# Depthwise convolution as 64x64 diagonal products in the four quarters of the array

**Profile.** The page is one execution under the profiler, slowest core; times in us unless marked ns, Lnnn a source line. Parts: engine busy times, 40 slices in busy tenths (PEclk is TensorE's granted clock), DMA queues, the critical chain, the costliest instruction groups (busy, mean ns, idle before and its releaser), DMA issues.

```text
span 4377.1 us, 40667 instructions; the slowest of 8 cores (4351.5 to 4377.1 us)
## 1 busy us (share of the span) xinstructions
PE 2883.3 (66%) x12366; PEld 1059.1 (24%) x12366; DVE 2014.6 (46%) x3440; ACT 1842.0 (42%) x2123; POOL 52.0 (1%) x94
## 2 busy tenths in 40 slices
PE   0000387888885633878888856389969992857767
PEld 0000132222221212322222212133323330323323
DVE  1443443446556653434465556534444442443343
ACT  0113233888784332348887843212212221442231
POOL 0000000000000000000000000000000001000000
PEclk9999998999897766989998977689979995878888
DMA  7887200000000331000000003411111115222322
GB/s 206 288 279 244 65 30 8 1 5 3 5 3 3 128 106 60 29 8 3 3 3 5 3 3 128 164 53 49 49 63 49 49 49 164 82 77 96 114 99 72
DMA packets 129472, 311.57 MB, mean 71 GB/s; under 512 B 31783, under 2 KB 72807, under 8 KB 125164
## 3 DMA queue, kind: packets, MB, share of 16 engines
q1 hardware_dynamic: 114478, 235.54, 16.2%
q0 software_dynamic: 14784, 73.44, 5.1%
HBM read 206.16 MB, written 98.60 MB: 70 GB/s over the span
## 4 chain that ended last, share of the span: by engine, by line
PE 51%; DVE 18%; ACT 10%; DMA 10%; issue 7%; SPq 1%; DVEq 1%; POOL 1%; ACTq 0%; POOLq 0%
PE sc L566 8%; PE accA L591 7%; PE p L727 6%; PE pwx L689 6%; PE accB L595 5%; PE pw L622 4%; ACT hsb L1315 3%; PE pq L514 3%; PE pv L528 3%; PE pk L521 3%; PE pib L606 2%; DMA wstg<-w2t 2%; PE pcx L703 2%; ACT q L1351 2%; DMA ring<-hs_sp 2%
## 5 line engine op out<-in xcount | busy, mean ns | idle before, releaser
L1219 ACT ACTIVATE ptil<-sc,negM 128x1024 bf16<-128x1024 f32 x1024 | 1043.3, 1149 | 216.0 <-PE sc L568 215.7
L727 PE MATMUL p<-w2q,ring 128*128 128x512 bf16 x2048 | 462.0, 389 | 187.2 <-DVE outt L1149 162.4
L689 PE MATMUL pwx<-xqd,w1q 128*128 128x512 bf16 x2048 | 466.0, 381 | 37.1 <-DVE hsc L1119 37.1
L595 PE MATMUL accB<-ptil,vres 128*65 128x512 bf16 x1024 | 399.8, 390 | 57.7 <-DVE tmpB L946 57.7
L566 PE MATMUL sc<-qres,kres 64*128 64x512 bf16 x1024 | 397.4, 388 | 52.3 <-ACT ptil L1219 5.3
L591 PE MATMUL accA<-ptil,vres 128*65 128x512 bf16 x1024 | 426.5, 416 | 0.9 <-ACT ptil L1219 0.8
L568 PE MATMUL sc<-qres,kres 64*128 64x512 bf16 x1024 | 408.8, 400 | 0.0
L1315 ACT ACTIVATE hsb<-pcx,convb_s 128x512 bf16<-128x512 f32 x256 | 166.6, 685 | 526.4 <-PE pcx L703 513.9
L727 PEld LDWEIGHTS p<-w2q,ring 128*128 128x128 bf16 x2048 | 203.5, 100 | 448.4 <-issue 220.3
L1119 DVE TENSOR_TENSOR hsc<-pwx,c1f 128x512 bf16<-128x512 f32 x256 | 171.8, 692 | 219.4 <-PE pwx L689 219.4
L689 PEld LDWEIGHTS pwx<-xqd,w1q 128*128 128x128 bf16 x2048 | 196.7, 98 | 298.7 <-issue 73.7
(11 more groups left out here) (183 smaller groups left out, 3309.9 us busy)
## 6 DMA issues: line engine op xcount, KB each, us to landing
hs_sp<-hsb SPq DMA_DIRECT2D x64, 512.0 KB, 2.6
ring<-hs_sp SPq DMA_DIRECT2D x8, 4096.0 KB, 16.1
wstg<-w1t SPq DMA_DIRECT2D x8, 2048.0 KB, 9.8
wstg<-w1t POOLq DMA_DIRECT2D x8, 2048.0 KB, 10.9
wstg<-w2t POOLq DMA_DIRECT2D x8, 2048.0 KB, 12.8
wstg<-w2t SPq DMA_DIRECT2D x8, 2048.0 KB, 10.3
xra<-x SPq DMA_DIRECT2D x32, 512.0 KB, 3.8
xrb<-x SPq DMA_DIRECT2D x32, 512.0 KB, 4.9
```

What stands on the lines that cost most here:

```text
L595: te.matmul(k.accB[:], V[:, 65:130], P[:, 512:1024], start=(kt == 0), stop=(kt == NKT - 1)).then_inc(q["av_mm"], 1)
L689: mm = te.matmul(k.pwx[j % 2][:], k.w1q[:, kc * DH + c * 128:kc * DH + (c + 1) * 128], k.xqd[:, kc * T + j * 512:kc * T + (j + 1) * 512], ...
L727: mm = te.matmul(k.p2[half][:, hh * 512:(hh + 1) * 512], k.ring[idx % 2][:, base:base + 128], k.w2q[:, c * H + hh * 512:c * H + (hh + 1) * ...
L1219: a.activation(k.ptil[g % 3][:], k.sc[g % 2][:], AF.Exp, bias=k.negM[:, p:p + 1], scale=1.0).then_inc(q["ex"], 1)
```

**Starting point.**

| what | value |
|---|---|
| three runs | 4376.85, 4379.25, 4401.36 us, median 4379.25 |
| profiled execution: span of the slowest core | 4377.1 us (all cores 4351.5 to 4377.1) |
| busy share of the span, PE / DVE / ACT | 66% / 46% / 42% |
| first feed-forward stage, from the first convolution matmul to the last | 2878.9 to 3621.5 us |
| PE busy, granted clock in 2900 to 3100 us | 181.55 of 200 us, 1.00 |
| projection `pwx` L689, PE, in 2878 to 3622 us | 450.3 us busy, 1989 matmuls |
| convolution `pcx` L703, PE | 189.6 us busy, 768 matmuls; 38.3 us waiting for `hsb` |
| SiLU `hsb` L1315, ACT | 685 ns each, 256 |
| maximum L1081 and minimum L1082, DVE | 1225 and 1218 ns each |
| eviction `hsc` L1119, DVE | 692 ns each |

**Computes.**

```python
h = bit_linear(x, w1)                              # 1024 -> 4096
h = depthwise_conv1d(h.transpose(0, 2, 1), conv_w, conv_b)   # 3 taps over time, per channel
h = h.transpose(0, 2, 1)
h = jax.nn.silu(h)
return bit_linear(h, w2)                           # 4096 -> 1024
```

**Modification.** The convolution works on two channel tiles at a time. Each 128x128 diagonal product becomes two 64x64 ones, placed by `tile_position` so that the four quarters of the array hold the lower and upper half of the channels of the two tiles. The results of the same half of both tiles share a PSUM bank, so a tile of `hsb` now holds 64 channels of each of the two tiles; bias and second-layer weights are put in that order on the host. There are four `hsc`, two `hsb` and four `pcx` buffers; the row of `s2` moves into the bank of `pbc1`. TensorE projects tiles 2g+2 and 2g+3 before the convolution of the pair g, and VectorE evicts both of them before its four maximum and minimum updates for the pair g.

```diff
+CHANNELS = np.arange(DH).reshape(HC // 2, 2, 2, 64).transpose(0, 2, 1, 3).reshape(DH)
...
-    k.diag = sb(st, "diag", [128, 3 * HC * 128], BF16)
+    k.diag = sb(st, "diag", [128, 3 * HC * 64], BF16)
     k.c1f = sb(st, "c1f", [128, T])
     k.crow = sb(st, "crow", [1, T])
-    k.hsc = [sb(st, f"hsc{i}", [128, T + 2], BF16) for i in range(2)]
-    k.hsb = sb(st, "hsb", [128, T], BF16)
+    k.hsc = [sb(st, f"hsc{i}", [128, T + 2], BF16) for i in range(4)]
+    k.hsb = [sb(st, f"hsb{i}", [128, T], BF16) for i in range(2)]
     k.macc = sb(st, "macc", [128, T], BF16)
     k.mincc = sb(st, "mincc", [128, T], BF16)
     k.s2row = sb(st, "s2row", [1, T])
     k.pwx = [ps(st, f"pwx{i}", [128, 512]) for i in range(2)]
-    k.pcx = [ps(st, f"pcx{i}", [128, 512]) for i in range(2)]
+    k.pcx = [ps(st, f"pcx{i}", [128, 512]) for i in range(4)]
     k.pam = ps(st, "pam", [128, 256])
-    k.prow = ps(st, "prow", [1, 512])
     k.pbc1 = ps(st, "pbc1", [128, 512])
...
-            sy.wait_ge(q["silu"], ((s * HC + c) + 1) * NT512)
-            sy.dma_start(k.hs_sp[s, c], k.hsb[:]).then_inc(q["hs_st"], 16)
+            sy.wait_ge(q["silu"], ((s * HC + c) // 2 + 1) * 2 * NT512 - 1 + c % 2)
+            sy.dma_start(k.hs_sp[s, c], k.hsb[c % 2][:]).then_inc(q["hs_st"][c % 2], 16)
...
         tensor_w1(te, k, s, 0)
-        for c in range(HC):
-            if c + 1 < HC:
-                tensor_w1(te, k, s, c + 1)
-            tensor_conv(te, k, s, c)
+        tensor_w1(te, k, s, 1)
+        for g in range(HC // 2):
+            if g + 1 < HC // 2:
+                tensor_w1(te, k, s, 2 * g + 2)
+                tensor_w1(te, k, s, 2 * g + 3)
+            tensor_conv(te, k, s, g)
...
-def tensor_conv(te, k, s, c):
-    q = k.sem
+def tensor_conv(te, k, s, g):
+    q = k.sem
+    G = s * HC // 2 + g
+    te.wait_ge(q["h_ev"], (G + 1) * 2 * NT512)
     for j in range(NT512):
-        n = (s * HC + c) * NT512 + j
-        te.wait_ge(q["h_ev"], (s * HC + c + 1) * NT512)
+        n = G * NT512 + j
         if n >= 2:
-            te.wait_ge(q["silu"], n - 1)
+            te.wait_ge(q["silu"], 2 * (n - 1))
         for tap in range(3):
-            mm = te.matmul(k.pcx[j % 2][:],
-                           k.diag[:, (c * 3 + tap) * 128:(c * 3 + tap + 1) * 128],
-                           k.hsc[c % 2][:, tap + j * 512:tap + j * 512 + 512],
-                           start=(tap == 0), stop=(tap == 2))
+            for half in range(2):
+                for side in range(2):
+                    c = 2 * g + side
+                    rows = slice(half * 64, half * 64 + 64)
+                    mm = te.matmul(
+                        k.pcx[(j % 2) * 2 + half][side * 64:side * 64 + 64, :],
+                        k.diag[rows, (c * 3 + tap) * 64:(c * 3 + tap + 1) * 64],
+                        k.hsc[c % 4][rows, tap + j * 512:tap + j * 512 + 512],
+                        start=(tap == 0), stop=(tap == 2), tile_position=(half * 64, side * 64))
         mm.then_inc(q["cv_mm"], 1)
 
 
...
     for i in range(3 * HC):
-        v.tensor_scalar(k.diag[:, i * 128:(i + 1) * 128], k.ident[:], k.convw_s[:, i:i + 1],
-                        None, op0=OP.mult)
-    for i in range(2):
+        v.tensor_scalar(k.diag[0:64, i * 64:(i + 1) * 64], k.ident[0:64, 0:64],
+                        k.convw_s[0:64, i:i + 1], None, op0=OP.mult)
+        v.tensor_scalar(k.diag[64:128, i * 64:(i + 1) * 64], k.ident[64:128, 64:128],
+                        k.convw_s[64:128, i:i + 1], None, op0=OP.mult)
+    for i in range(4):
         v.memset(k.hsc[i][:, 0:1], 0.0)
         ins = v.memset(k.hsc[i][:, T + 1:T + 2], 0.0)
...
         vector_h(v, k, s, 0)
-        for c in range(HC):
-            if c + 1 < HC:
-                vector_h(v, k, s, c + 1)
-            n = s * HC + c
-            v.wait_ge(q["silu"], (n + 1) * NT512)
-            if c == 0:
-                v.wait_ge(q["minit"], s + 1)
-            else:
-                v.wait_ge(q["mm_done"], 2 * n)
-            v.tensor_tensor(k.macc[:], k.macc[:], k.hsb[:], op=OP.max).then_inc(q["mm_done"], 1)
-            v.tensor_tensor(k.mincc[:], k.mincc[:], k.hsb[:], op=OP.min).then_inc(q["mm_done"], 1)
+        vector_h(v, k, s, 1)
+        for g in range(HC // 2):
+            if g + 1 < HC // 2:
+                vector_h(v, k, s, 2 * g + 2)
+                vector_h(v, k, s, 2 * g + 3)
+            for half in range(2):
+                n = s * HC + 2 * g + half
+                v.wait_ge(q["silu"], (n // 2 + 1) * 2 * NT512 - 1 + half)
+                if n == s * HC:
+                    v.wait_ge(q["minit"], s + 1)
+                else:
+                    v.wait_ge(q["mm_done"], 2 * n)
+                v.tensor_tensor(k.macc[:], k.macc[:], k.hsb[half][:], op=OP.max
+                                ).then_inc(q["mm_done"], 1)
+                v.tensor_tensor(k.mincc[:], k.mincc[:], k.hsb[half][:], op=OP.min
+                                ).then_inc(q["mm_done"], 1)
...
-        if s * HC + c >= 2:
-            v.wait_ge(q["cv_mm"], (s * HC + c - 1) * NT512)
-        v.tensor_tensor(k.hsc[c % 2][:, 1 + j * 512:1 + (j + 1) * 512], k.pwx[j % 2][:],
+        if s * HC + c >= 4:
+            v.wait_ge(q["cv_mm"], ((s * HC + c) // 2 - 1) * NT512)
+        v.tensor_tensor(k.hsc[c % 4][:, 1 + j * 512:1 + (j + 1) * 512], k.pwx[j % 2][:],
                         k.c1f[:, j * 512:(j + 1) * 512], op=OP.mult).then_inc(q["h_ev"], 1)
 
 
...
-        for c in range(HC):
+        for g in range(HC // 2):
+            G = s * HC // 2 + g
             for j in range(NT512):
-                n = (s * HC + c) * NT512 + j
-                a.wait_ge(q["cv_mm"], n + 1)
-                if j == 0 and s * HC + c > 0:
-                    a.wait_ge(q["hs_st"], 16 * (s * HC + c))
-                    a.wait_ge(q["mm_done"], 2 * (s * HC + c))
-                a.activation(k.hsb[:, j * 512:(j + 1) * 512], k.pcx[j % 2][:], AF.Silu,
-                             bias=k.convb_s[:, c:c + 1], scale=1.0).then_inc(q["silu"], 1)
+                a.wait_ge(q["cv_mm"], G * NT512 + j + 1)
+                for half in range(2):
+                    if j == 0 and G > 0:
+                        a.wait_ge(q["hs_st"][half], 16 * G)
+                        a.wait_ge(q["mm_done"], 2 * (2 * G - 1 + half))
+                    a.activation(k.hsb[half][:, j * 512:(j + 1) * 512],
+                                 k.pcx[(j % 2) * 2 + half][:], AF.Silu,
+                                 bias=k.convb_s[:, 2 * g + half:2 * g + half + 1], scale=1.0
+                                 ).then_inc(q["silu"], 1)
 
 
...
-        cb=np.ascontiguousarray(arr("ffn_conv_b").reshape(HC, 128).T),
-        w2t=np.ascontiguousarray(arr("ffn_w2").T),
+        cb=np.ascontiguousarray(arr("ffn_conv_b")[CHANNELS].reshape(HC, 128).T),
+        w2t=np.ascontiguousarray(arr("ffn_w2").T[CHANNELS]),
```

More of the change, by code:

```diff
@@ L204, in declare @@
         diag_ok c1_bc c1_cp minit h_mm h_ev cv_mm silu mm_done am_tp am_red s2_ok s2_tp s2_row s2_st
-        hs_st w1_ld xqd_ld crow_ld
+        w1_ld xqd_ld crow_ld
         w2_ld srow0 srow1 sb_mm sb_cp qmul qrnd qsub o_neg o_mm o_var o_std o_mb o_ln o_add
@@ L208, in declare @@
     k.sem = {n: es.enter_context(nc.semaphore(n)) for n in names}
-    for n, c in dict(w_ld=2, wsp=2, qsp=2, xra_ld=3, wsb_ld=2, tb_dma=2, xrb_ld=4, x2_st=4,
+    for n, c in dict(w_ld=2, wsp=2, qsp=2, xra_ld=3, wsb_ld=2, tb_dma=2, xrb_ld=4, x2_st=4, hs_st=2,
                      ring_ld=2, x2r_ld=2, out_st=2).items():
@@ L329, in sync_program @@
         for c in range(HC):
-            sy.wait_ge(q["silu"], ((s * HC + c) + 1) * NT512)
-            sy.dma_start(k.hs_sp[s, c], k.hsb[:]).then_inc(q["hs_st"], 16)
+            sy.wait_ge(q["silu"], ((s * HC + c) // 2 + 1) * 2 * NT512 - 1 + c % 2)
+            sy.dma_start(k.hs_sp[s, c], k.hsb[c % 2][:]).then_inc(q["hs_st"][c % 2], 16)
         sy.wait_ge(q["s2_row"], (s + 1) * 4)
         sy.dma_start(k.s2_sp[s][None, :], k.s2row[:]).then_inc(q["s2_st"], 16)
-    sy.wait_ge(q["hs_st"], 16 * NSEQ * HC)
+    for i in range(2):
+        sy.wait_ge(q["hs_st"][i], 16 * NSEQ * HC // 2)
     sy.wait_ge(q["s2_st"], 16 * NSEQ)
@@ L654, in tensor_ffn1 @@
                 te.wait_ge(q["c1_cp"], s * NT512 + j)
+            if s > 0 and j == 0:
+                te.wait_ge(q["s2_row"], 4 * s)
             te.matmul(k.pbc1[:], k.ones1f[:], k.crow[0:1, j * 512:(j + 1) * 512],
@@ L675, in tensor_ffn1 @@
             for t4 in range(4):
-                mm = te.matmul(k.prow[0:1, t4 * 128:(t4 + 1) * 128],
+                mm = te.matmul(k.pbc1[0:1, t4 * 128:(t4 + 1) * 128],
                                k.s2s[:, tg * 4 + t4:tg * 4 + t4 + 1], k.identf[:],
@@ L1105, in vector_ffn1 @@
             v.wait_ge(q["s2_tp"], s * 4 + tg + 1)
-            v.tensor_copy(k.s2row[0:1, tg * 512:(tg + 1) * 512], k.prow[0:1, :]
+            v.tensor_copy(k.s2row[0:1, tg * 512:(tg + 1) * 512], k.pbc1[0:1, :]
                           ).then_inc(q["s2_row"], 1)
```

**After the run.** Slower: a run takes 0.69% more time than it did.

The changed kernel takes 4413.68 us (median of 19 runs, 4401.81 to 4472.83) beside 4380.81 us of the kernel before on the same chip. The ratio is 1.0069, 95% interval 1.0048 to 1.0089, so about 30 us more. The profiled execution has a span of 4441.1 us on its slowest core, core 0 (all cores 4393.8 to 4441.1).

What follows compares the result with a forecast made beforehand. The prediction took TensorE, waiting on VectorE once per channel tile, to bound the first feed-forward stage. 4379 + 30 (longer pairs) + 20 (lowered clock) = about 4430 us, range 4395 to 4490.

Steps and rivals of the forecast that it cites:

- the outcome given the most weight, slower by over 1%: Whole kernel: slower by over 1% given chance 0.56, beside 0.38 for within 1% and 0.06 for faster by over 1%.
- Four quarters at once would shrink the convolution: First feed-forward stage: four quarter matmuls start together, so two tiles' convolution matmuls need 2.6 us instead of 5.2 us.
- A pair would take 22.6 us undisturbed: First feed-forward stage: each pair of tiles takes 0.9 to 1.0 us more than before; 32 pairs give +30 us.
- The chain to the resumption: From convolution start through SiLUs, four maximum/minimum updates, eviction and handover, TensorE resumes projecting after 11.6 us.
- Six blocks of projection: Projection left in a pair after TensorE resumes: 6 x 1.81 = 10.9 us.
- the 0.1 us for the change of mode: TensorE in each pair of tiles: changing modes adds 0.1 us to the pair's 22.6 us.
- the beginnings and ends of the two sequences: First feed-forward stage: the ends of the two sequences were taken to be alike, adding no time.
- The idle time would lower the clock and cost 20 us: First feed-forward stage: TensorE idling drops some matmuls to half rate, 1 us lost in two pairs of three, +20 us.
- The wait would be 3.4 us: First feed-forward stage: TensorE idles about 3.4 us in each pair, where it idled 0.61 us.
- The diagonals would stay hidden behind loads: Building the convolution's diagonals: stays hidden behind loads, with no time added to the sum.
- If VectorE freed the buffers as early as before: Strongest faster case: quarters overlap, most pairs save 2.6 us, 4379 - 32 x 2.6 = about 4296 us; faster by over 1%: 0.06.
- the term put highest: The pair term in the first feed-forward stage: 32 pairs at 0.9 to 1.0 us more each, +30 us.

**Why the prediction was right, and which of its steps were not.**

The forecast was about 50 us more, 4430 us within 4395 to 4490; the kernel takes 4413.68 us, 1.0069 times the kernel before (interval 1.0048 to 1.0089), about 30 us more. Direction and range held; the size was put too high, and the outcome given the most weight, slower by over 1%, did not come. The main cause of the slowdown is the lowered TensorE clock after a wait that the new order made long: VectorE runs four maximum and minimum updates in a row before it frees the projection buffers, TensorE idles 2.98 us per pair of tiles instead of twice 0.61 us, and behind that wait the granted clock falls from 1.00 to 0.50 in 16 of 28 pairs on every core, 1.69 us each, 27 us together. With twelve unused matmuls put into the wait, which left the moment of its end as it was, the clock fell to 0.50 in no pair, and the stage from its first projection to its last SiLU took 749.6 us instead of 776.7 us (before: 759.8 us).

- **Four quarters at once would shrink the convolution, and little of that would reach the end.** Right. 24 quarter matmuls take 1.49 us, where six whole ones took 1.46 us. Eight SiLUs in one burst of 4.78 us and four updates (4.74 us to the eviction) follow, and TensorE resumes 11.01 us after the convolution's start. The Trainium skill, "TensorEngine Tiling (Array Packing)", section "Performance Considerations", says that tiling speeds up the matmuls but not the emptying of PSUM, which may then bound; the trace agrees, with waits of 0.98 and 0.32 us for SiLUs within the convolution.
- **A pair would take 22.6 us undisturbed, 0.9 to 1.0 us more than before, +30 us in all.** This term was mis-sized: it takes 21.47 us, against 21.66 us for two tiles before. Two sizes failed. The chain to the resumption was put at 11.6 us and is 11.01 us, since SiLUs in a row start every 0.58 us ((4.78 - 0.69) / 7), not every 0.67 us. Six blocks of projection were put at 10.9 us, from a group of 16 matmuls that took 3.61 us with its overlapping tail; from the resumption to the next convolution they take 10.45 us, mode change included. No row gave the 0.1 us for the change of mode; in the traces a matmul starts 0.16 us before the one ahead ends on the whole array and 0.07 us across a change, so it is 0.09 us. Without the loss of clock the stage's middle part is 10.2 us shorter than before, not 30 us longer: 28 x 0.19 = 5.3 us in the pairs, and the rest at the beginnings and ends of the two sequences and between them, which the prediction took to be alike.
- **The idle time would lower the clock and cost 20 us, 1 us in two pairs of three.** The mechanism was right and was the larger part, not the smaller: 1.69 us in 16 of 28 pairs, 27 us. The Trainium skill, "TensorE: Matmul & The Clock Gate", section "HAM oscillation — how this bites in real kernels", describes loops whose waits send the array back to half rate again and again; the trace agrees, with a granted clock of 0.50 behind waits of 2.98 us.
- **The wait would be 3.4 us.** It is 2.98 us, mostly by the shorter SiLU chain. The 0.61 us that the prediction set beside it was the wait of one tile, so a pair of tiles waited 1.22 us before.
- **The diagonals would stay hidden behind loads.** Wrong. 192 operations over 64 partitions take 48 us, 0.25 us each, and the first projection starts 59.0 us after the first load instead of 50.1 us. With 96 operations over 128 partitions they took 14.11 us, and that time was 52.2 us: the matmul behind it waited for a load again. The prediction had no row for the price of the smaller operation.
- **If VectorE freed the buffers as early as before, the kernel would end faster, at about 4296 us.** Right in kind. With two of the four updates put behind the first two evictions the wait is 0.52 us, a pair takes 19.02 us, and the kernel took 4338.36 us beside 4413.38 us of the kernel before on the chip of that run, 0.985 times (interval 0.978 to 0.992). The size of the gain per pair was right (21.66 - 19.02 = 2.6 us): the middle of the stage took 681.2 us, 78.6 us less than before. The whole stage gained less, 869.2 - 802.1 = 67 us and not the 83 us forecast, since the diagonals' 8.9 us and 1.9 us behind the last SiLU were missing in the estimate, and fewer than 32 pairs gain. So the change lost to the kernel before by VectorE's order of work, not by the quarters.

The sum, by the marks of the stage: +8.9 us for the diagonals, -10.2 us for the pairs at full clock, +27.1 us for the clock, +1.9 us behind the last SiLU, where two more updates stand: 27.7 us, beside a measured 30 us with an interval of 21 to 39 us. The errors of size, 30 forecast for -10, 20 for +27, and nothing for +9 and +2, partly offset each other. That the total came out within the range was in part luck: the term put highest had the wrong sign.

**What to carry to other kernels.**

When work is batched to make one engine's part shorter, the parts of the other engines are batched too, and a queue that must run them in a row holds back whatever stands behind; spread them between the operations that free buffers, as was worth 95 us here with the same work. Price a wait on TensorE by what the clock does behind it as well as by its length. Price a set-up loop by the operation it really issues: 192 operations over 64 partitions took 48 us, where 96 over 128 partitions took 14.11 us for the same diagonals.

**What was not expected of the hardware.**

- The clock fell after the wait was over. In one pair it was 1.00 through the wait of 2.98 us and for 1.2 us of full work behind it, then 0.50 for 3.4 us. Over all such pairs of the eight cores the fall came 0.4 to 1.3 us after the end of the wait and always lasted 3.4 us. Equal waits did this in 16 of 28 pairs.
- The place of the fall drifted against the kernel's own moments: in the first sequence on core 0 it came 0.67, 0.42, 1.16, 0.91, 0.66, 0.40, 1.14 and 0.89 us after the end of the wait. What sets apart the 12 equal waits without a fall was not tested.
- Operations of VectorE over 64x64 elements, in turn on the lower and the upper 64 partitions, started every 0.25 us, one behind the other; the same operation over 128x64 started every 0.147 us (14.11 / 96) and over 128x128 every 0.16 us. Their own durations hardly differ (0.232 to 0.241, 0.231 and 0.247 us). Why the small ones did not overlap was not tested.
